# Two extra matmuls after the transposes of attention's first four tiles

## The edit

After turn_x of tiles 0 to 3, two matmuls with the identity as weights and 512 columns of the query weights as moving data write bank 7. Nothing reads what they write, and no semaphore is added.

```diff
                 for k in range(KD):
                     mm = pe.transpose(m.bank(6)[:, 0, k * P:(k + 1) * P], h[:, k * P:(k + 1) * P], m.ident)
                 mm.then_inc(q["xT"], 1)
+                if t < 4:
+                    for _ in range(2):
+                        pe.matmul(m.bank(7)[:, 0, :], m.ident, wq[:, 0, 0:512], start=True, stop=True)
```

## The program it belongs to

```python
kv_in = layernorm(tab_x, tab_g, tab_b)
q = layernorm(layernorm(x, vid_g, vid_b) @ Wq, q_g, q_b)
k = layernorm(kv_in @ Wk, k_g, k_b)
v = kv_in @ Wv
...
sim = jnp.einsum('bhid,bhjd->bhij', q, k)
attn = jax.nn.softmax(sim, axis=-1)
out = jnp.einsum('bhij,bhjd->bhid', attn, v)
...
return out @ Wo + bo
```

## The kernel as it stood

| what | value |
|---|---|
| time, median of 3 runs | 871.98 us (866.47 to 873.96) |
| the profiled execution, its own time | 871.13 us |
| its span | 869.4 us |
| TensorE matmul busy | 672.5 us (77%) |
| TensorE weight load busy | 538.7 us (62%) |
| VectorE / ScalarE / GpSimd busy | 520.5 / 322.0 / 319.4 us |
| mean granted TensorE clock | 0.85 of full |

### Its profile

How to read it: one execution, slowest core, us unless ns; L and a number is a source line. 1 busy time by engine, 2 the same in 40 slices (tenths; PEclk the granted TensorE clock), 3 DMA queues, 4 the chain that set the end, 5 groups by cost and what they waited for, 6 DMA issues and landing times. The chain is left out here.

```text
span 869.4 us, 14545 instructions
## 1 busy us (share of the span) xinstructions
PE 672.5 (77%) x4086; PEld 538.7 (62%) x4087; DVE 520.5 (60%) x1478; ACT 322.0 (37%) x610; POOL 319.4 (37%) x474
## 2 busy tenths in 40 slices
PE   4528963656675468999999774289999999999992
PEld 3414542223342245787777653289999999999992
DVE  3689988788898428877777624523333333333331
ACT  5675654478889426555555420000000000000000
POOL 5210000399899411222221100323444444444421
PEclk9958975556667569999999985589999999999997
DMA  6512212300000093000000002136666666666743
GB/s 203 151 26 42 46 28 90 79 1 1 0 1 0 0 338 100 13 25 26 25 25 19 25 25 74 60 122 178 182 182 181 181 181 181 181 181 181 187 121 109
DMA packets 64381, 81.99 MB, mean 94 GB/s; under 512 B 27993, under 2 KB 51497, under 8 KB 64137
## 3 DMA queue, kind: packets, MB, share of 16 engines
q1 hardware_dynamic: 54102, 64.85, 24.3%
q0 software_dynamic: 8448, 13.91, 8.3%
q10 hardware_dynamic: 1779, 2.60, 1.0%
HBM read 69.99 MB, written 13.46 MB: 96 GB/s over the span
## 5 line engine op out<-in xcount | busy, mean ns | idle before, releaser
L1963 PEld LDWEIGHTS banks<-arena,late 128*128 128x128 f32 x1248 | 147.7, 194 | 4.4 <-issue 2.5
L1963 PE MATMUL banks<-arena,late 128*128 128x128 f32 x1248 | 148.1, 278 | 1.9 <-DVE arena L1997 1.3
L1975 PE MATMUL banks<-early,arena 128*128 x624 | 141.2, 379 | 0.8 <-DVE arena L2005 0.8
L1975 PEld LDWEIGHTS banks<-early,arena 128*128 128x128 f32 x624 | 115.5, 190 | 15.3 <-issue 1.2
L1937 ACT ACTIVATE arena<-banks 128x256 f32<-128x256 f32 x39 | 15.0, 384 | 285.0 <-PE banks L1953 285.0
L1997 DVE TENSOR_TENSOR arena<-banks,arena 128x1024 f32<-128x1024 f32 x39 | 47.8, 1225 | 114.2 <-PE banks L1963 114.2
L1925 POOL DMA_INDIRECT sum_dram<-arena x39 | 62.1, 1592 | 27.9 <-POOL arena L1923 27.9
L1916 POOL DMA_INDIRECT arena<-y_dram,arena x39 | 48.8, 1250 | 28.1 <-POOL arena L1914 28.1
L2005 DVE TENSOR_TENSOR arena<-banks,keep 128x256 f32<-128x256 f32 x39 | 16.6, 425 | 70.0 <-PE banks L1975 70.0
L1416 PE MATMUL banks<-late,arena 128*128 128x384 f32 x128 | 49.5, 534 | 2.2 <-ACT arena L1333 1.2
L1462 PE MATMUL banks<-late,arena 128*128 128x256 f32 x192 | 49.0, 408 | 0.0
(11 more groups left out here) (296 smaller groups left out, 1367.5 us busy)
## 6 DMA issues: line engine op xcount, KB each, us to landing
late<-in_L_ffn_W_dram SPq DMA_DIRECT2D x39, 1024.0 KB, 6.4
early<-in_L_ffn_W_dram SPq DMA_DIRECT2D x8, 1024.0 KB, 12.7
sum_dram<-keep SPq DMA_DIRECT2D x17, 128.0 KB
keep<-in_x_dram SPq DMA_DIRECT2D x4, 512.0 KB, 10.5
arena<-in_L_ffn_w_dram POOLq DMA_DIRECT2D x2, 1024.0 KB, 7.1
y_dram<-keep SPq DMA_DIRECT2D x16, 128.0 KB
out_dram<-sum_dram SPq DMA_DIRECT2D x4, 512.0 KB, 5.5
keep<-in_L_ffn_b_dram SPq DMA_DIRECT2D x1, 1024.0 KB, 5.2
```

The costliest lines, as they stand in the source:

```text
L1963: mm = pe.matmul(h_ps[:, j, :], w1[p][:, k, j * P:(j + 1) * P], xT[:, k * P:(k + 1) * P], start=(k == 0), stop=(k == KD - 1))
L1975: mm = pe.matmul(m.bank(5)[:, 0, 0:D], hT[p][:, k * P:(k + 1) * P], w2[:, bass.ds(of[2], 1), k, :].rearrange("p e d -> p (e d)"), start=(k ...
```

## Expected

The prediction took TensorE's clock to slow attention's serial first tiles. Terms -0.7, -3.0 and +0.2 summed to -3.5 us, counted as -3 for a possible partial clock drop: 868.9 us, range 864.5 to 872.8.

## Measured

The kernel now needs 0.84% less time.

The changed kernel took 862.91 us (median of 22 runs, 860.88 to 869.53), the kernel before 871.57 us (22 runs, 866.47 to 876.23): ratio 0.9916, 95% interval 0.9897 to 0.9935. The profiled execution took 862.21 us with a span of 860.5 us, 8.9 us shorter than the span of before. The mean granted clock went from 0.850 to 0.859. Lines of the changed kernel behind the insertion are numbered three higher; L1387 is the inserted pair.

What follows compares the result with a forecast made beforehand.

Steps and rivals of the forecast that it cites:

- The first pair: Ahead of tile 0's query: 1.7 us in a 0.96 gap delays it 0.7, earlier clock rise returns 1.4; net -0.7 us.
- The second pair: Between tiles 0 and 1: 0.9 us covers half a 1.77 us gap; if the clock holds, -3.0 us.
- The third and fourth pairs: Later first tiles: third fits a 1.75 us gap; fourth delays a query by up to 0.9, mostly absorbed: +0.2 us.
- the 3.5 summed: Attention's first tiles: the prediction's terms sum to -3.5 us, counted as -3 because the clock may still drop in part.
- The step that failed: After the first tiles: TensorE is busy nearly without gaps, so an earlier start should reach the end; no separate size given.

Runs made afterwards that it cites:

- the pair of tile 1 with the delay: Kernel before plus only the two matmuls behind tile 1's transposes and two unread matmuls (1.88 us) ahead of tile 5's probabilities' transposes: 867.88 us, ratio 0.9955.
- the change with the delay: Changed kernel plus two unread matmuls (1.88 us) ahead of tile 5's probabilities' transposes: 872.88 us, ratio to the kernel before 1.0005.
- the pair of tile 0: Kernel before plus only the two unread matmuls behind tile 0's transposes: 872.64 us, ratio 1.0015.

## Review

### Why the prediction was wrong

**The main cause.** The kernel is faster by 0.84% (862.91 us against 871.57) chiefly because attention's tail, its last tiles some 170 us behind the change, now mostly comes at instants at which TensorE's clock does not fall; the faster first tiles are the smaller part. The number that shows it: unread matmuls (nothing uses their result) in the tail's gaps alone, with nothing at attention's start, brought the ratio to 0.9944, two thirds of the gain, and the change added to that kernel brought nothing more (0.9952). The other way round, with 1.88 us of unread matmuls added in the middle of the changed attention, the whole gain was gone (ratio to the kernel before 1.0005 instead of 0.9916), and the trace of that kernel has the clock at 0.50 in the tail, from 500 to 505 us, where the changed kernel has 1.00. Its tail was worse than that of the kernel before (58.4 us against 52.3 in the profiled executions), so that run shows what the tail's clock is worth, and not its exact share in the gain.

**The forecast and what came.** The forecast was 868.9 us, 3 us faster, with 864.5 to 872.8 as the range; 862.91 us lies below it. The direction was right, the size was not.

**The first pair was sized too small.** The prediction gave the two matmuls behind the first tile's transposes 1.7 us at half clock, and a net gain of 0.7 us. They took 3.62 us, because a float32 matmul stands as two instructions in the rows (the count was x4 for two), and 0.85 us is the price of one instruction. The clock did rise sooner, but the statistics that VectorE takes of the first query came 0.37 us later than before, counted from attention's start, not 0.7 sooner. All later pairs took 1.88 us at full clock, not 0.9.

**The second pair did what was said, with some luck.** That it would keep the clock up between tile 0 and tile 1, worth 3.0 us, was right: the transposes took 0.87 us in place of 1.54, the query 2.75 in place of 5.08. With this pair alone the start of attention was 2.8 us shorter. But the prediction had it cover half of a gap of 1.77 us; at its real length it filled the gap, and whether half would have held the clock was not tried. The third and fourth pairs cost nothing at that point in the trace: the lead was 2.59 us at the query of tile 1 and 2.59 at that of tile 3. So the first tiles gave about 2.5 us of the 3.5 summed.

**The step that failed** is the sentence that TensorE is busy nearly without gaps later, so that an earlier start reaches the end unchanged; the tail's clock was a term put at nothing. The sentence holds up to the values of tile 13 (the matmuls of the probabilities with v). Behind that, with no queries and scores left, TensorE waits 1.8 us for VectorE and 1.0 us for ScalarE in each tile, and there the clock fell in the kernel before (values 2.83 us in place of 1.84, output 4.13 in place of 2.84), but not in the changed one until the last tile: 3.1 us between the two profiled executions. In other kernels it fell for two tiles, and the tail took 58 to 60 us instead of 49. An earlier arrival is no gain in itself there: the pair behind tile 1's transposes alone came as early as the whole change and was no faster than the kernel before (ratio 1.0012), because its tail ran at half clock.

**Why an early change decides it.** What moves the clock's first rise against the work, or adds work in between, moves the tail against the instants at which the clock can fall. Two runs argue for that: the same 1.88 us of matmuls in the middle of attention took the fall out of one kernel (from 1.0012 to 0.9955) and put it into the other (from 0.9916 to 1.0005). The traces agree with it. Read from windows of 0.25 us, from the clock's first rise in attention to ScalarE's copy of tile 12's values it was 168.3 and 168.7 us in the two executions that kept the clock (the change; the pair of tile 1 with the delay) and 166.3, 169.4, 169.7 and 170.0 us in the four that lost it (the pair of tile 1, the kernel before, the change with the delay, the pair of tile 0). What sets these instants was not tested. It is not a certain escape either: the times of one kernel spread over 6 to 13 us. Of the kernel before 15 of 22 runs were above 870 us, of the changed kernel none of 22, of the changed kernel with the matmuls in the middle 8 of 12. The mean granted clock of each run goes with its time: in the 35 runs of the kernel before beside four of the experiments it was 0.851 to 0.853 in the 18 that took up to 868.5 us, and 0.841 to 0.851 in the 17 that took 870.7 or more.

The page "TensorE: Matmul & The Clock Gate" of the Trainium skill says (Part 1) that what the gate looks at runs free of the program, so that one kernel shows different numbers of slow matmuls from run to run. The traces here agree with that: in three kernels with the same code up to there the clock first rose 9.7, 10.1 and 11.4 us behind attention's start (its first VectorE instruction). The same page of the Trainium skill (HAM oscillation) ties the loss to single long idle gaps of TensorE; here the clock fell with no gap longer than 1.81 us just ahead of it, so the measurement goes further than that rule.

**What stays open.** Each kernel has one trace, so how often each loses its clock in the tail is read from its times and mean clocks, not counted. With matmuls in the tail's gaps of both kernels the 2.5 us of the first tiles could not be found in the times (means 864.35 without the change and 863.97 with it); where they went was not settled, and with it the exact split of the gain. The 0.9 us ahead of attention and the 2.4 us behind it in the first pair of traces were not isolated. Behind attention the eight executions took 333.2 to 335.6 us to their end without relation to the change, and attention started at 299.6 to 302.7 us.

### What to carry to other kernels

When a stage has gaps in which TensorE's clock may fall or not, its time depends on when it comes, and a change far ahead of it can gain or lose more there than where it acts. Before crediting a small change that warms or delays TensorE, add the same delay elsewhere: a gain that turns into nothing by 1.9 us of added work was one of timing. Here filling the gaps themselves, in the stage that has them, brought two thirds of the gain (ratio 0.9944 against 0.9916), and all 12 runs of that kernel were under 868 us.

### What the runs showed of the hardware that had not been expected

The granted clock fell to 0.50 in a stretch in which TensorE worked between gaps of 1.0 and 1.8 us, and stayed at 1.00 in the same stretch of another kernel with the same gaps; which of the two it is was turned over in both directions by 1.88 us of matmuls about 108 us earlier (tail of 58.4 us instead of 49.2 in one kernel, 49.4 instead of 60.0 in the other). And a float32 matmul of 512 columns took 0.94 us at full clock and 1.81 at half (1.88 and 3.62 for two), in two instructions each.
